# Linear attention in pairs of head groups, local attention in half pieces, and a new static order

## What was changed

Linear attention: `st` becomes three buffers (the third lies over `padded`), the value matmuls of groups 2n and 2n+1 are issued together, alternating between their 32-row strips, and the values of a pair come after the scores of its second group and, for the first pair, of group 2. Local attention: for `t` = 1 the piece `c` = 0 is turned, copied and multiplied for 64 queries only. The scheduler's model gets a new price for narrow transposes, another seed and a later time for the load of the masks, which act on the static order alone.

```diff
     def transpose(self, out, src, ident):
-        self.spend(out, src, 109, 1, 2)
+        self.spend(out, src, 109 if cols(out) > 64 else 75, 1, 2)
...
-    LEFT, NEAR, DRAW = 0.4, 3.0, 51
+    LEFT, NEAR, DRAW = 0.4, 3.0, 40
...
-        self.qm, self.st, self.vm = [self.take(4, P), self.take(4, P)], self.take(4, P), self.take(4, P)
+        self.qm, self.vm = [self.take(4, P), self.take(4, P)], self.take(4, P)
+        mark = self.used
+        self.st = [self.take(4, P), self.take(4, P), v2(self.padded.rearrange("p a b -> p (a b)")[:, 0:4 * P], P)]
+        self.used = mark
...
                 e.matmul(self.a, self.k[:, here], self.qm[g % 2].rearrange("p a b -> p (a b)")).then_inc(*self.post("scores", t, g))
-                e.wait_ge(*(yield self["masked", t, g]))
-                e.wait_ge(*(yield self["spread_v", t]))
-                for j in range(4):
-                    last = e.matmul(self.b[rows, 0:P], self.vm[:, j, rows], self.st[:, j, :], start=False, skip_group_check=True)
-                last.then_inc(*self.post("intra", t, g))
+                if g >= 2:
+                    yield from self.pe_intra(e, t, g - 2)
...
+    def pe_intra(self, e, t, pair):
+        e.wait_ge(*(yield self["masked", t, 2 * pair + 1]))
+        e.wait_ge(*(yield self["spread_v", t]))
+        for j in range(4):
+            for g in (2 * pair, 2 * pair + 1):
+                rows = slice(32 * g, 32 * g + 32)
+                last = e.matmul(self.b[rows, 0:P], self.vm[:, j, rows], self.st[(4 * t + g) % 3][:, j, :], start=False, skip_group_check=True)
+        last.then_inc(*self.post("intra", t, pair))
...
-                if g:
-                    e.wait_ge(*(yield self["intra", t, g - 1]))
-                elif t:
-                    e.wait_ge(*(yield self["intra", t - 1, 3]))
-                e.tensor_tensor(self.st, v2(self.a, P), over(self.c["keys_up_to_query"].unsqueeze(1), [P, 4, P]), ALU.mult).then_inc(*self.post("masked", t, g))
+                n = 4 * t + g - 3
+                if n >= 0:
+                    e.wait_ge(*(yield self["intra", n // 4, n % 4 // 2]))
+                e.tensor_tensor(self.st[(4 * t + g) % 3], v2(self.a, P), over(self.c["keys_up_to_query"].unsqueeze(1), [P, 4, P]), ALU.mult).then_inc(*self.post("masked", t, g))
...
-    CHUNKS = {0: [(0, slice(0, P))], 1: [(0, slice(P // 2, P)), (1, slice(0, P))]}
+    CHUNKS = {0: [(0, slice(0, P), 0, P)], 1: [(0, slice(P // 2, P), P, P // 2), (1, slice(0, P), 0, P)]}
...
-        width = len(self.chunks) * P
+        width = sum(queries for _, _, _, queries in self.chunks)
...
-                    last = e.transpose(self.turned[i][:, j, self.at[c] * P:(self.at[c] + 1) * P], self.half[:, i, first:first + P], b.c["ident"])
+                    last = e.transpose(self.turned[i][:, j, at:at + n], self.half[0:n, i, first:first + P], b.c["ident"][0:n, 0:n])
...
-                    last = e.matmul(self.pv[i * HD:(i + 1) * HD, j * P:(j + 1) * P], self.v[rows, c, head * HD:(head + 1) * HD],
-                                    self.pt[rows, i, j, self.at[c] * P:(self.at[c] + 1) * P],
+                    last = e.matmul(self.pv[i * HD:(i + 1) * HD, j * P:j * P + n], self.v[rows, c, head * HD:(head + 1) * HD],
+                                    self.pt[rows, i, j, at:at + n],
...
-            e.dma_start(staged, packed_dram["masks"]).then_inc(*core.post((0, "load", "masks"), 16, FIRST_LATENCY))
+            e.dma_start(staged, packed_dram["masks"]).then_inc(*core.post((0, "load", "masks"), 16, FIRST_LATENCY + 2000))
```

More of the change, by code:

```diff
@@ L987, in pe @@
             for g in range(4):
-                rows = slice(32 * g, 32 * g + 32)
                 e.wait_ge(*(yield self["one_head", t, g]))
@@ L1020, in act @@
         for t in range(TILES):
-            e.wait_ge(*(yield self["intra", t, 3]))
+            e.wait_ge(*(yield self["intra", t, 1]))
             e.activation(self.o[:, t * P:(t + 1) * P], self.b[:, 0:P], ACT.Copy).then_inc(*self.post("o", t))
@@ L1073, in pool @@
                 if t:
-                    e.wait_ge(*(yield self["intra", t - 1, 3]))
+                    e.wait_ge(*(yield self["intra", t - 1, 1]))
                 e.tensor_tensor(self.vm, over(self.v_tok[:, t:t + 1, :], [P, 4, P]), v2(self.c["head_of_col_group"], P), ALU.mult).then_inc(*self.post("spread_v", t))
@@ L2525, in __init__ @@
         self.nk, self.mask, self.chunks = nk, b.m[f"band64_{t}"], self.CHUNKS[t]
-        self.at = list(reversed(range(len(self.chunks))))
-        width = len(self.chunks) * P
+        width = sum(queries for _, _, _, queries in self.chunks)
         banks = b.a, b.b
@@ L2553, in pe_values @@
             for i in range(2):
-                for c, _ in self.chunks:
+                for c, _, at, n in self.chunks:
                     first = j * self.nk + c * P
-                    last = e.transpose(self.turned[i][:, j, self.at[c] * P:(self.at[c] + 1) * P], self.half[:, i, first:first + P], b.c["ident"])
+                    last = e.transpose(self.turned[i][:, j, at:at + n], self.half[0:n, i, first:first + P], b.c["ident"][0:n, 0:n])
         last.then_inc(*b.post("turn", "p_turned", tag))
@@ L2560, in pe_values @@
         for j in range(2):
-            for c, rows in self.chunks:
+            for c, rows, at, n in self.chunks:
                 for i in range(2):
                     head = 4 * self.u + 2 * j + i
-                    last = e.matmul(self.pv[i * HD:(i + 1) * HD, j * P:(j + 1) * P], self.v[rows, c, head * HD:(head + 1) * HD],
-                                    self.pt[rows, i, j, self.at[c] * P:(self.at[c] + 1) * P],
+                    last = e.matmul(self.pv[i * HD:(i + 1) * HD, j * P:j * P + n], self.v[rows, c, head * HD:(head + 1) * HD],
+                                    self.pt[rows, i, j, at:at + n],
                                     start=(c == 0), stop=(c == len(self.chunks) - 1), skip_group_check=True)
```

## What the kernel has to compute

```
inter = einsum('bqhk,bhkv->bqhv', q_c, W)
qk    = einsum('bqhd,bkhd->bhqk', q_c, k_c) * mask      # lower triangle
intra = einsum('bhqk,bkhv->bqhv', qk, v_c)
W_new = W + einsum('bchk,bchv->bhkv', k_c, v_c)
```

```
sim  = einsum('bhwid,bhwjd->bhwij', bq, bk)
mask = (i < j) | (i > j + WINDOW) | (j == -1)
attn = softmax(where(mask, -max, sim))
out  = einsum('bhwij,bhwjd->bhwid', attn, bv)
```

## Where the time went without the edit

| | |
|---|---|
| median of 3 runs | 3441.6 us |
| the three runs | 3441.05, 3441.6, 3454.4 us |
| the profiled execution, its own time | 3456.71 us |
| its span | 3455.4 us |
| mean granted clock | 0.94 |
| PE busy | 2962.8 us, 86% |
| VectorE busy | 2381.0 us, 69% |
| ScalarE busy | 2253.5 us, 65% |
| GpSimd busy | 1389.7 us, 40% |

### Profiler output for the unedited kernel

The page is one execution under the profiler, slowest core; times in us unless marked ns, Lnnn a source line. Parts: engine busy times, 40 slices in busy tenths (PEclk is TensorE's granted clock), DMA queues, the critical chain, the costliest instruction groups (busy, mean ns, idle before and its releaser), DMA issues. The chain is left out here.

```text
span 3455.4 us, 56004 instructions
## 1 busy us (share of the span) xinstructions
PE 2962.8 (86%) x20100; PEld 1948.3 (56%) x20100; DVE 2381.0 (69%) x6076; ACT 2253.5 (65%) x4890; POOL 1389.7 (40%) x1308
## 2 busy tenths in 40 slices
PE   3567889999989999989999787796998989889987
PEld 2446666756645655545555455584766767554444
DVE  4898775667777767667786899776556464656653
ACT  3555755545856766667777776783886857667753
POOL 2556454543534744224473646454122132111210
PEclk9679999999999999999999997998999989989995
DMA  6445322312200011210010213445334255233120
GB/s 240 140 110 163 98 88 69 108 50 79 70 9 1 1 33 41 54 48 16 1 53 4 82 59 95 145 137 148 97 93 134 88 159 146 60 65 71 39 50 7
DMA packets 209437, 272.16 MB, mean 79 GB/s; under 512 B 39560, under 2 KB 147272, under 8 KB 207176
## 3 DMA queue, kind: packets, MB, share of 16 engines
q1 hardware_dynamic: 184840, 191.11, 19.7%
q0 software_dynamic: 24320, 77.47, 7.4%
HBM read 217.02 MB, written 54.00 MB: 78 GB/s over the span
## 5 line engine op out<-in xcount | busy, mean ns | idle before, releaser
L382 ACT ACTIVATE scratch<-psum 128x512 f32<-128x512 f32 (+5 forms) x1804 | 836.0, 495 | 630.6 <-PE psum L328 462.1
L328 PE MATMUL psum<-scratch 128*128 128x128 f32 (+16 forms) x8016 | 925.6, 318 | 94.1 <-ACT scratch L382 36.7
L474 POOL TENSOR_TENSOR scratch<-scratch 128x512 f32<-128x512 f32 (+3 forms) x536 | 611.3, 1157 | 604.1 <-DVE scratch L435 186.0
L328 PEld LDWEIGHTS psum<-scratch 128*32 128x32 f32 (+8 forms) x8016 | 589.5, 146 | 404.1 <-issue 177.6
L382 ACT ACTIVATE scratch<-scratch 128x512 f32<-128x512 f32 (+8 forms) x856 | 395.5, 469 | 215.8 <-DVE scratch L404 134.0
L374 ACT ACT_TABLE_LOAD x396 | 508.1, 1283 | 15.7 <-DVE scratch L404 6.2
L404 DVE TENSOR_TENSOR scratch<-psum,scratch 128x512 f32<-128x512 f32 (+3 forms) x712 | 381.1, 547 | 137.7 <-ACT scratch L382 104.0
L418 DVE TENSOR_TENSOR_SCAN psum<-psum,scratch 128x512 f32<-128x512 f32 x256 | 308.6, 1221 | 84.0 <-ACT psum L382 53.2
L348 PE MATMUL psum<-w_constants,scratch 128*128 128x128 f32 (+2 forms) x1944 | 326.9, 288 | 40.6 <-POOL scratch L474 15.5
L382 ACT ACTIVATE psum<-scratch 128x255 f32<-128x255 f32 (+1 forms) x528 | 220.3, 456 | 196.2 <-DVE scratch L404 195.3
L353 PE MATMUL psum<-w_constants,scratch 128*128 128x128 f32 x1056 | 194.4, 323 | 156.6 <-DVE scratch L404 156.1
(11 more groups left out here) (109 smaller groups left out, 4315.2 us busy)
## 6 DMA issues: line engine op xcount, KB each, us to landing
scratch<-b_and_c_out SPq DMA_DIRECT2D x256, 256.0 KB
slots_out<-scratch SPq DMA_DIRECT2D x112, 128.0 KB, 2.7
q_stack<-scratch SPq DMA_DIRECT2D x72, 192.0 KB, 2.6
scratch<-q_out SPq DMA_DIRECT2D x96, 96.0 KB
scratch<-slots_in SPq DMA_DIRECT2D x16, 512.0 KB
q_out<-scratch SPq DMA_DIRECT2D x40, 192.0 KB, 3.0
scratch<-slots_in SPq DMA_DIRECT2D x16, 448.0 KB
scratch<-q_stack SPq DMA_DIRECT2D x24, 288.0 KB
```

The lines of the kernel that those rows point to most:

```text
L328: return self.engine.matmul(out, lhsT, rhs, start=start, stop=stop, **kw)
L382: return self.engine.activation(out, src, function, **kw)
L474: return self.engine.tensor_tensor(out, a, b, op)
```

## Forecast, written ahead of the run

TensorE was taken to bound linear attention, and local attention in part; 18 us from paired values and 9 us from half pieces gave 27 us less, 3415 us, range 3388 to 3442.

## Measured

Change in run time: +1.8%.

| | before | after |
|---|---|---|
| median | 3446.89 us (10 runs) | 3508.07 us (9 runs) |
| ratio, with its 95% interval | 1 | 1.0183 (1.0161 to 1.0204) |
| span of the profiled execution | 3455.4 us | 3508.7 us |
| mean granted clock | 0.94 | 0.935 |
| PE busy | 2962.8 us | 3023.8 us |

The change makes the kernel slower by 1.8%, 61 us. The forecast was 27 us faster, 3415 us, in a range up to 3442 us.

The account below looks back on a forecast made before the run.

Parts of the forecast that it names:

- The half pieces were priced as a saving of TensorE: Local attention, 64 units: four narrower transposes and four narrower value matmuls save 0.3 us each unit, 20 us, 9 at the end.
- TensorE bounds linear attention: Linear attention: TensorE busy 95.6 of 100 us; alternating pairs save 0.8 us for each of 32, 26 us, 18 at the end.
- where I had 1.32: Linear attention: a pair's 16 value records, alternating between two halves of the rows, take about 1.32 us instead of 2.14.
- The order of the whole program, drawn anew: Whole program: the static instruction order is drawn anew by the change, taken as 15 us either way.
- the strongest way to a slower time: Scan and expert stages: the new order loses more overlap than the change gives; time about 3460 us.
- A quarter of the copies out of PSUM goes: Local attention, half pieces: a quarter of each copy out of PSUM goes, off the path for most units.

## Looking back

### Why the prediction was wrong

The main cause: in local attention the change turns the half piece, 64 queries by 128 keys, with a transpose of 64 rows, between transposes of 128 rows. Each change of height on TensorE costs time, and no row shows that the narrower operand saves any. Eight transposes of a unit take 1.91 us instead of 1.04. With nothing but these transposes put back to full height, and the order of all instructions kept, the changed kernel takes 3440.13 us instead of 3508.07: 68 us less, and the whole loss of 61 us is gone. What is left of the change is within the noise of nothing (ratio 0.9985 to the kernel before, 0.9968 to 1.0003).

- **The half pieces were priced as a saving of TensorE of 0.3 us a unit, 20 us in all, 9 us at the end.** This is the step that failed. The narrow value matmuls did save, 14 us over the 64 units. The four narrower transposes, which I priced by their width, added 52 us in the changed kernel, 0.8 us a unit, and 48 when the changed code was put into the instruction order of the kernel before. The row I priced them from was one of equal shapes in a row. In the trace, full transposes start every 0.109 us; where the height changes, the next transpose starts only 0.202 us (half to full) or 0.259 us (full to half) after the last. The weight loads of the eight stretch from 0.86 to 1.72 us with them. Even the saving by width is not there: eight matmuls of the half ones' shape in a row, elsewhere in the kernel before, take 1.10 us, where eight full transposes take 1.04. The Trainium skill, TensorEngine Tiling (Array Packing), Key Properties, says: "Changing tiling mode (not just tile) drains the TensorE", and 64 rows and 128 rows are two of its modes. The traces agree: 0.109 us within one height, 0.202 and 0.259 across. I had read no rule and no row on a change of height before I forecast, though the trace of the kernel before had such rows: at full clock, after a full record of 128 moving columns the next one starts a median of 0.11 us later if it is full too, and 0.20 us later if it has 64 rows or only 32 or 64 columns of weights; after one of 512 moving columns it is 0.43 and 0.52 us.
- **TensorE bounds linear attention, so that what leaves it shortens the program; 26 us saved, 18 at the end.** The saving was right and even too low per pair: 16 records alternating between two strips take 1.07 us, as 8 in one strip did, where I had 1.32; the value matmuls fell from 64 to 31 us of TensorE, waits left out. That it reaches the end was wrong, a second step that failed. With nothing changed but the value matmuls issued in pairs, at the order of the kernel before, it took 3444.7 us against 3440.71, ratio 1.0006 (0.9984 to 1.0027). From the first mask of linear attention to the last it is 365 us in the kernel before, with the pairs alone and in the changed kernel. TensorE's busy share between 600 and 700 us fell from 95.6% to 88.6%, so a high busy share at full clock had not meant that nothing else set the pace. Which chain sets it, of the streams' steps through TensorE, VectorE and GpSimd, no run shows; the granted clock of the stage also fell, from 0.98 to 0.96. The Trainium skill, TensorE: Matmul & The Clock Gate, Part 3, says that matmuls in different tiles of the array run concurrently; these pairs agree: a record of the one strip starts a median of 7 ns after that of the other, and there are twice as many in the same 1.07 us.
- **The order of the whole program, drawn anew, taken as 15 us either way.** That was of the right size, a little low. The old code with the new seed and load time was slower by 0.63% (0.41 to 0.86%), about 22 us. The changed code in its own order and in that of the kernel before, both with full-height turning, came to 3440.13 and 3437.06 us, with no difference between the two orders. Hence the order by itself is not what made the measured result, though it was the cause that I named as the strongest way to a slower time. It does set how much the half-height transposes cost: with them the changed code lost 0.65% in the order of the kernel before, 1.28% with the seed and the load time put back, which draws a third order, and 1.83% in its own.
- **A quarter of the copies out of PSUM goes.** I had counted this off the path for most units. In the order of the kernel before, the narrow copies, the narrow value matmuls and the pairs together gave 0.2% (ratio 0.9979, 0.9962 to 0.9997), 7 us. The copies were not timed apart.

What stays open: the half-height transposes cost about the same TensorE time in both orders (48 and 52 us), but 33 us of the program in the order of the kernel before (3469.85 against 3437.06) and 68 in the changed kernel's own. A lower clock goes with the difference. In the kernel's own order the mean granted clock, as a median of all executions, is 0.935 with half-height transposes and 0.944 without, and the profiled local stretch has 116 us at half clock against 61; in the order before, the clock is the same with and without. By estimate, 55 us more at half speed hold up to 27 us of work, most of the 35 us in question. Why the clock fell in one order and not in the other is open. Nor was it tried to put the half pieces' transposes together, all of one height and then all of the other; by the 1.10 us for eight of their shape in a row, that would avoid most of the changes and still save nothing against full height.

### What to carry to other kernels

Price a matmul by what stands before and behind it in the order. A smaller contraction between full ones is not free: here each change from 64 to 128 rows or back cost 0.09 to 0.15 us beyond the 0.11 us cadence, and no row shows a gain of the narrower transposes to set against it. If part of a tile is not needed, narrow the side that does not change the height, as in the value matmuls here, which gave 14 us, or leave the height alone and let the surplus be overwritten. Before pricing a new shape, look in the trace of the old kernel for a run of that shape and for a place where it follows another.

A busy share of 95% does not prove that an engine sets the pace: 32 us of TensorE's work were taken from such a stretch, and the time of the whole did not move.

To test a part of a kernel whose order is made by a scheduler, freeze the order first: charge the old prices and emit the new instructions. Two orders of the same code differed by 0.6%, about as much as the code's own effect at the order before.

### What the runs showed of the hardware

- Transposes of float32 data, 128 by 128, start every 0.109 us in a row; a 64-row one and a full one by turns take 0.46 us a pair (0.202 + 0.259) instead of 0.22. Float32 matmuls of 64 rows, 128 columns of weights and 64 moving columns in a row start every 0.112 us.
- Elsewhere too a record that goes from full weights to 64 rows, or to 32 or 64 columns of weights, starts some 0.09 us later than one that stays: 0.203 instead of 0.111 us after 128 moving columns, 0.522 instead of 0.431 after 512 (medians of the kernel before, at full clock). Why a half transpose waits 0.259 us after a full one, and not 0.20, is not shown.
- Value matmuls into two different 32-row strips of PSUM, alternating, run side by side: 16 records in 1.07 us where one strip takes 1.07 us for 8. The loads of their 32-column weights, 0.11 us each, overlap two by two: 16 in 0.81 us, as 8 of one strip in 0.80.
- The narrow value matmuls of 64 rows by 64 columns go from 0.092 to 0.066 us a record when their moving side is halved from 128 to 64 columns, so halving it saves less than a third.
- With the half-height transposes the same instruction order ran at a mean granted clock of 0.935 instead of 0.944; at another order it made no difference.
